# Down projections of the experts in two layers: operands split on the chip, three rounded products for each one

## The edit

The down weights of an expert are copied by ScalarE into a tile of the rounded format (`w2_high`), and VectorE writes what is left over the weights themselves (`w2.rounded`, the same memory in the rounded type). VectorE splits the hidden tiles in the same way. `down_tensor` does three rounded products for each float32 one. The high parts lie in memory that held the normed tokens; layer 0's first two `hid_high` and `hid_low` lie behind the split buffers. The loops of the engines call the new functions; VectorE's turn of the next expert's tokens is moved ahead, and two groups of the cross-attention's splits are moved behind the last experts' work. Layer 1's zeroing of `hid_long` moves into the branch that uses it.

```diff
+        def w2_scalar(self, act, ex, w2):
+            act.wait_ge(w2.landed, w2.value)
+            if ex >= 2:
+                self.wait(act, "down_mm", ex - 1)
+            for m in range(self.ht):
+                act.copy(self.w2_high[ex % 2][:, m, :], w2.view[:, m, :]).then_inc(self.raised("w2_high"), 1)
+
+        def w2_vector(self, dve, ex, w2):
+            for m in range(self.ht):
+                self.wait(dve, "w2_high", ex * self.ht + m + 1)
+                dve.tensor_tensor(w2.rounded[:, m, :], w2.view[:, m, :], self.w2_high[ex % 2][:, m, :],
+                                  ALU.subtract).then_inc(self.raised("w2_low"), 1)
+
+        def hidden_vector(self, dve, ex):
+            self.wait(dve, "hid", (ex + 1) * self.ht)
+            if ex >= 2:
+                self.wait(dve, "down_mm", ex - 1)
+            dve.tensor_copy(self.hid_high[ex % 2], self.hid[ex % 2]).then_inc(self.raised("hid_high"), 1)
+            self.wait(dve, "hid_high", ex + 1)
+            dve.tensor_tensor(self.hid_low[ex % 2], self.hid[ex % 2], self.hid_high[ex % 2],
+                              ALU.subtract).then_inc(self.raised("hid_low"), 1)
+
         def down_tensor(self, pe, ex, w2):
             if ex >= 2:
                 self.wait(pe, "out_a", ex - 1)
-            pe.wait_ge(w2.landed, w2.value)
-            self.wait(pe, "hid", (ex + 1) * self.ht)
+            self.wait(pe, "hid_low", ex + 1)
+            high, low, w_high = self.hid_high[ex % 2], self.hid_low[ex % 2], self.w2_high[ex % 2]
             for m in range(self.ht):
-                s = pe.matmul(banks[6 + ex % 2][:, :], self.hid[ex % 2][:, m, :], w2.view[:, m, :], start=(m == 0),
-                              stop=(m == self.ht - 1))
+                self.wait(pe, "w2_low", ex * self.ht + m + 1)
+                pe.matmul(banks[6 + ex % 2][:, :], high[:, m, :], w_high[:, m, :], start=(m == 0), stop=False)
+                pe.matmul(banks[6 + ex % 2][:, :], high[:, m, :], w2.rounded[:, m, :], start=False, stop=False)
+                s = pe.matmul(banks[6 + ex % 2][:, :], low[:, m, :], w_high[:, m, :], start=False, stop=(m == self.ht - 1))
             s.then_inc(self.raised("down_mm"), 1)
...
     def experts0_vector(dve):
...
+        moe0.rows_vector(dve, 0)
         for ex in range(E0):
-            moe0.rows_vector(dve, ex)
-            if ex == 3:
+            if ex + 1 < E0:
+                moe0.rows_vector(dve, ex + 1)
+            moe0.hidden_vector(dve, ex)
+            if ex < E0 - 1:
+                moe0.w2_vector(dve, ex, weights[f"e{ex}_w2"])
+            if ex == 2:
                 for s in x1.split_order[0:KT]:
                     x1.split_vector(dve, s)
+            if ex == E0 - 2:
+                moe0.w2_vector(dve, E0 - 1, weights[f"e{E0 - 1}_w2"])
...
     def experts0_scalar(act):
...
         for ex in range(E0):
             moe0.wait(act, "up_mm", ex + 1)
...
+            if ex == E0 - 1:
+                for s in x1.split_order[KT:2 * KT]:
+                    x1.split_scalar(act, s)
+            else:
+                moe0.w2_scalar(act, ex, weights[f"e{ex}_w2"])
             if ex:
                 moe0.out_scalar(act, ex - 1)
...
             if ex == E0 - 2:
-                for s in x1.split_order[KT:2 * KT]:
-                    x1.split_scalar(act, s)
+                moe0.w2_scalar(act, E0 - 1, weights[f"e{E0 - 1}_w2"])
...
     def experts1_vector(dve):
...
             if ex + 1 < E1:
                 moe1.rows_vector(dve, ex + 1)
+            moe1.hidden_vector(dve, ex)
+            if ex < E1 - 1:
+                moe1.w2_vector(dve, ex, expert_weights[3 * ex + 2])
+            if ex == E1 - 2:
+                moe1.w2_vector(dve, E1 - 1, expert_weights[3 * E1 - 1])
...
     def experts1_scalar(act):
...
+            if ex < E1 - 1:
+                moe1.w2_scalar(act, ex, expert_weights[3 * ex + 2])
             if ex:
                 moe1.out_scalar(act, ex - 1)
+            if ex == E1 - 2:
+                moe1.w2_scalar(act, E1 - 1, expert_weights[3 * E1 - 1])
```

More of the change, by code:

```diff
@@ L91, in build_program, with rounded @@
     x = sbuf("x_tok", [P, NT, DIM])
-    xn = sbuf("xn_tok", [P, NT, DIM])
-    xnT = sbuf("xnT", [P, KT, TOK])
+    def rounded(name, first, n):
+        with nc.sbuf_tensor(name + "_below", [P, first], F32) if first else ExitStack():
+            with nc.sbuf_tensor(name, [P, n], F32R) as t:
+                return t
+    normed_r = [rounded(f"normed_r{i}", i * NT * DIM, NT * DIM) for i in range(2)]
+    normed_long_r, normed_rest_r = rounded("normed_long_r", 0, HT1 * DIM), rounded("normed_rest_r", HT1 * DIM, HT1 * P)
+    normed = sbuf("normed", [P, 2 * NT * DIM])
+    xn = normed[:, 0:NT * DIM].rearrange("p (i d) -> p i d", i=NT)
+    xnT = normed[:, NT * DIM:].rearrange("p (k t) -> p k t", k=KT)
     cols = sbuf("cols", [P, NCOLS])
@@ L104, in build_program @@
     SPLIT_ARENA = (8 - (NW - SPLIT_SLOT)) * SLOT
-    with nc.sbuf_tensor("below_split", [P, SPLIT_SLOT * SLOT], F32):
-        with nc.sbuf_tensor("split", [P, 8, KT, DIM], F32R) as split:
-            pass
+    ARENA = 23424
+    split = rounded("split", SPLIT_SLOT * SLOT, 8 * SLOT)[:, :].rearrange("p (s k n) -> p s k n", s=8, k=KT)
+    SLOT1 = HT1 * DIM
+    wview_r = [rounded(f"slot{i}_r", i * SLOT, SLOT)[:, :].rearrange("p (k n) -> p k n", k=KT) for i in range(NW)]
+    SLOTS1_AT = [NW * SLOT + i * SLOT1 for i in range(3)] + [i * SLOT1 for i in range(NW * SLOT // SLOT1)]
+    slots1_r = [rounded(f"long_slot{i}_r", at, SLOT1)[:, :].rearrange("p (k n) -> p k n", k=HT1) for i, at in enumerate(SLOTS1_AT)]
+    HID0_AT, DOWN1_AT, HID1 = SPLIT_ARENA + 2 * SLOT, 11712, HT1 * P
+    hid0_r = [rounded(f"hid0_r{i}", NW * SLOT + HID0_AT + i * DIM, DIM) for i in range(4)]
+    w2_long_r = rounded("w2_long_r", NW * SLOT + DOWN1_AT, SLOT1)
+    hid1_r = [rounded(f"hid1_r{i}", NW * SLOT + DOWN1_AT + SLOT1 + i * HID1, HID1) for i in range(3)]
     wmem = sbuf("weights", [P, NW * SLOT])
@@ L110, in build_program @@
     wview = [w.rearrange("p (k n) -> p k n", k=KT) for w in wslot]
-    ARENA = 23424
     EXPERTS_END = ARENA - 4 * DIM - 3 * KT * CTX
@@ L206, in __init__ @@
         def __init__(self, slot, name, chunk, value):
-            self.slot, self.view, self.source = slot, wview[slot], A[name][chunk]
+            self.slot, self.view, self.rounded, self.source = slot, wview[slot], wview_r[slot], A[name][chunk]
             self.landed, self.value = weight_in[slot], value
@@ L427, in __init__ @@
             self.qT = L(self.tiles, TOK)
-            v1, kT1 = L(CTX // P, DIM), L(KT, CTX)
+            v1 = L(CTX // P, DIM)
+            self.kT1_at = L.at
+            kT1 = L(KT, CTX)
             self.qblk = [L(P) for _ in range(2)] if masked else []
@@ L1455, in build_program @@
         "bias_v", "scattered", "ids_in", "ids_f", "ids_mm", "ids_v", "rows_out", "tok_mm", "tok_v", "up_mm", "hid",
-        "silu", "down_mm", "out_a", "added")}
+        "silu", "w2_high", "w2_low", "hid_high", "hid_low", "down_mm", "out_a", "added")}
     gather_in = [sem(f"gather_in{i}") for i in range(4)]
@@ L1486, in __init__ @@
                            "rows_out": 16, "tok_mm": n, "tok_v": n, "up_mm": n * (1 if layer == 0 else 4),
-                           "hid": n * hidden_tiles, "silu": n * hidden_tiles * layer, "down_mm": n, "out_a": n,
+                           "hid": n * hidden_tiles, "silu": n * hidden_tiles * layer,
+                           "w2_high": n * hidden_tiles, "w2_low": n * hidden_tiles, "hid_high": n, "hid_low": n, "down_mm": n, "out_a": n,
                            "added": NT * chosen}
@@ L1700, in rows_vector, with down_layout @@
             dve.tensor_copy(self.tokT[ex % 2], blocks(banks[ex % 2][:, :], KT)).then_inc(self.raised("tok_v"), 1)
+        def down_layout(self, w2_high, hid_high, hid_low):
+            self.w2_high, self.hid_high, self.hid_low = w2_high, hid_high, hid_low
+        def w2_scalar(self, act, ex, w2):
[17 more added lines that the diff above has]
+                              ALU.subtract).then_inc(self.raised("hid_low"), 1)
         def down_tensor(self, pe, ex, w2):
@@ L1943, in build_program @@
     moe0.rest_semaphores()
+    assert x1.kT1_at == HID0_AT
+    moe0.down_layout([blocks(z[:, :], HT0) for z in normed_r], [blocks(z[:, :], HT0) for z in hid0_r[0:2]],
+                     [blocks(z[:, :], HT0) for z in hid0_r[2:4]])
     SH_DOWN = (7, 4, 5, 6)
@@ L2121, in experts0_scalar @@
         moe0.if_over(act, rest)
+        act.wait_ge(sh_pool.sem, sh_pool.at(NT))
+        act.wait_ge(sh_mm.sem, sh_mm.at(KT + NT))
         for ex in range(E0):
@@ L2491, in build_program @@
     L = Layout()
-    SLOT1 = HT1 * DIM
     slots1 = [L(SLOT1) for _ in range(3)] + [wmem[:, i * SLOT1:(i + 1) * SLOT1] for i in range(NW * SLOT // SLOT1)]
@@ L2501, in build_program @@
     expert_silu = [EXPERTS_L(3 * P) for _ in range(3)]
+    REST1 = EXPERTS_L.at
     moe1.rest_layout(EXPERTS_L)
```

(23 more changed lines are left out.)

## What the kernel has to compute

```python
# layer 0
h = gelu(einsum('bsd,edh->besh', an, re_w1) + re_b1)
routed = einsum('bse,besh,ehd->bsd', gates, h, re_w2) + einsum('bse,ed->bsd', gates, re_b2)
# layer 1
h = einsum('td,edh->teh', xf, w1) + b1
g = einsum('td,edh->teh', xf, w3) + b3
y = einsum('teh,ehd,te->td', silu(h) * g, w2, cw) + cw @ b2
```

## Where the time went without the edit

| what | value |
|---|---|
| median of 3 runs | 1964.44 us (1964.02 to 1966.61) |
| profiled execution, its own time | 1969.93 us |
| its span | 1968.1 us |
| granted TensorE clock, mean | 0.971 |
| PE busy | 1840.4 us, 94% of the span, 10722 records |
| PEld (weight loads) busy | 1249.7 us, 63% |
| DVE busy | 680.9 us, 35% |
| ACT busy | 560.0 us, 28% |
| POOL busy | 217.5 us, 11% |
| DMA | 247.27 MB, mean 126 GB/s |

### Its profile

How to read it: one execution, slowest core, us unless ns; L and a number is a source line. 1 busy time by engine, 2 the same in 40 slices (tenths; PEclk the granted TensorE clock), 3 DMA queues, 4 the chain that set the end, 5 groups by cost and what they waited for, 6 DMA issues and landing times.

```text
span 1968.1 us, 26646 instructions
## 1 busy us (share of the span) xinstructions
PE 1840.4 (94%) x10722; PEld 1249.7 (63%) x10722; DVE 680.9 (35%) x1653; ACT 560.0 (28%) x1255; POOL 217.5 (11%) x309
## 2 busy tenths in 40 slices
PE   5999999999999999899999978999898999999995
PEld 3677777777646445546777745777545544788883
DVE  4243353343344665321000155555425311111111
ACT  2333343333203226212222334444325100111110
POOL 0000000000004232321111031111001110000001
PEclk8999999999999999899999999999899999999998
DMA  5011021011311011209999730102212400777772
GB/s 199 22 44 43 22 86 43 22 43 65 129 64 44 22 44 44 108 26 327 353 348 358 250 95 33 49 33 92 108 43 86 156 23 17 287 307 307 307 292 85
DMA packets 44824, 247.27 MB, mean 126 GB/s; under 512 B 5929, under 2 KB 6433, under 8 KB 21904
## 3 DMA queue, kind: packets, MB, share of 16 engines
q1 hardware_dynamic: 31776, 215.32, 29.2%
q0 software_dynamic: 6000, 17.58, 2.8%
q10 hardware_dynamic: 6912, 12.52, 1.7%
HBM read 229.83 MB, written 15.57 MB: 125 GB/s over the span
## 4 chain that ended last, share of the span: by engine, by line
PE 84%; DVE 6%; issue 5%; DMA 2%; POOL 2%; ACT 1%; POOLq 0%; DVEq 0%; SPq 0%; ACTq 0%
PE bank L224 26%; PE bank L566 25%; PE bank L1708 10%; PE bank L230 8%; PE bank L708 3%; PE bank L736 3%; PE bank L2583 2%; PE bank L662 2%; PE bank L655 2%; PE bank L1693 1%; POOL ids L1622 1%; DVE norm_small L289 1%; PE bank L1236 1%; DVE x_tok L1757 0%; PE bank L1259 0%
## 5 line engine op out<-in xcount | busy, mean ns | idle before, releaser
L566 PE MATMUL bank<-split 128*128 128x512 f32 x2208 | 547.5, 400 | 24.1 <-DVE split L539 12.1
L566 PEld LDWEIGHTS bank<-split 128*128 128x128 f32 x2208 | 406.3, 189 | 154.5 <-issue 31.6
L224 PE MATMUL bank<-xnT,weights 128*128 128x512 f32 (+1 forms) x592 | 248.5, 580 | 4.7 <-DVE xnT L898 3.1
L224 PEld LDWEIGHTS bank<-arena,weights 128*128 128x128 f32 x1984 | 230.8, 192 | 29.7 <-issue 29.7
L224 PE MATMUL bank<-arena,weights 128*128 128x128 f32 (+1 forms) x1984 | 239.8, 280 | 3.2 <-DVE arena L1700 1.8
L224 PEld LDWEIGHTS bank<-xnT,weights 128*128 128x128 f32 x592 | 114.3, 195 | 132.8 <-issue 124.9
L1708 PE MATMUL bank<-weights,arena 128*128 128x512 f32 x368 | 164.4, 592 | 0.0
L230 PE MATMUL bank<-weights,arena 128*128 128x512 f32 x288 | 136.7, 626 | 7.3 <-ACT arena L2466 5.3
L1708 PEld LDWEIGHTS bank<-weights,arena 128*128 128x128 f32 x368 | 66.9, 190 | 69.3 <-issue 69.3
L2696 DVE SCALAR_TENSOR_TENSOR arena<-bank,cols,arena 128x128 f32<-128x128 f32 x96 | 30.5, 349 | 214.4 <-PE bank L224 213.5
L1700 DVE COPY arena<-bank 128x512 f32<-128x512 f32 x47 | 32.5, 691 | 201.9 <-PE bank L1693 201.4
(11 more groups left out here) (286 smaller groups left out, 1914.0 us busy)
## 6 DMA issues: line engine op xcount, KB each, us to landing
weights<-in_L_ffn_re_w SPq DMA_DIRECT2D x62, 1024.0 KB, 8.4
weights<-in_L_w SPq DMA_DIRECT2D x20, 1408.0 KB, 11.9
arena<-in_ctxT SPq DMA_DIRECT2D x24, 1024.0 KB, 4.9
arena<-in_L_w SPq DMA_DIRECT2D x12, 1408.0 KB, 8.6
weights<-in_L_w_full SPq DMA_DIRECT2D x10, 1280.0 KB, 9.4
expert_out<-arena ACTq DMA_DIRECT2D x47, 256.0 KB, 8.3
weights<-in_L_ffn_sw SPq DMA_DIRECT2D x9, 1024.0 KB, 5.0
arena<-in_L_w_full SPq DMA_DIRECT2D x6, 1280.0 KB, 9.5
```

Of the source, the lines that this page charges most:

```text
L224: s = pe.matmul(out, w[:, k, j0:j0 + m], rhs(k), start=(k == 0), stop=(k == KT - 1))
L566: s = pe.matmul(bank[:, :], still, moving, start=(n == 0), stop=(n == len(order) - 1))
```

## Measured

Faster: a run takes 1.7% less time than it did.

The changed kernel takes 1931.53 us (median of 4 runs, 1926.89 to 1932.7) against 1964.28 us before (4 runs): 32.75 us less. The ratio is 0.9826, with a 95% interval of 0.9809 to 0.9844.

A forecast was written before the change was run, and what follows sets the result against it. TensorE was taken to bound both expert loops: 32 us less there (18 in layer 0, 14 in layer 1), cut by loop ends and layer 0's transfers to 28 to 30 us, giving 1935 us, range 1924 to 1948.

The forecast's parts named there:

- The main cause: Both expert loops: TensorE bounds, and three rounded products per float32 down product take 32 us off it.
- The gain per product: Down projection: 0.858 us a float32 product against 0.71 us for three rounded ones, 0.147 us gained on each of 220.
- The added work: Splits on mostly idle ScalarE and VectorE, VectorE about 4.7 us of a 6.85 us period; parts should be ready in time.
- the floor of the transfers: Layer 0's loop: transfers allow about 7.07 us an expert, not 6.85; fully bound, 11 us gained there instead of 18.
- The strongest way to a slower kernel: Late down weights hold ScalarE, then TensorE: 1.2 us in each of 31 experts, near 1970 us; chance of slower 0.04.
- The ends: Ends of the expert loops: expected to cost a microsecond or two.

## Looking back

### Why the prediction was right

It forecast 1935 us within 1924 to 1948, and 1931.5 us was measured. The mechanism was right; that the total came within 4 us is in part luck, since three of its terms were off and offset each other.

The main cause held. One down product of 128x128 by 128x512 takes TensorE 0.858 us as a float32 matmul and 0.69 us as three rounded ones at 0.23 us each, and TensorE bounds both expert loops. The period fell from 7.44 to 6.78 us in layer 0 and from 16.31 to 15.29 us in layer 1. With all the splitting kept and only the float32 products put back, the kernel took 1965.3 us, a ratio of 0.9988 (0.9971 to 1.0005) to the kernel before: the shorter products are the whole gain. Three rounded products are cheaper than one float32 product by about a fifth. The Trainium skill says in "FP8 and Floating Point Precision", section "TensorE Precision Notes", that true FP32 takes four passes through the array; the traces roughly agree, as 0.858 us is 3.7 times the 0.23 us of one rounded product.

The gain per product was a little undersized. It was put at 0.147 us, from a group of rounded products of the key projection (0.238 us each); 7.44 - 6.78 = 0.66 us over four products is 0.165 us, and 1.02 us over six is 0.17 us. The group that it was read from follows a float32 product, and its first record holds the engine for about 0.4 us (the first two weight loads start at 1125.69 and 1126.12 us). Another group in the trace of before (start us, duration us, group, count) shows the pace without that:

```profile
118.62 5.70 PE L566 MATMUL bank<-split 128*128 128x512 f32 x24
```

Less a last tail of 0.39 us this is 0.231 us each, as in the changed kernel's down projection, and would have given 0.165 us. For 220 products 0.165 us is 36 us; in the profiles both loops together got shorter by 35.7 us (19.3 and 17.8 us, less the 1.4 us by which layer 1's first expert had run longer before at a lower granted clock), where 32 us was forecast.

The added work was rightly taken as free. VectorE's busy time in a stretch of 130 us of layer 0's loop rose from 11.75 to 81 us, and TensorE waited for none of it there. VectorE was put at 4.7 us of a period and took 4.2. With rounded products but only two experts of each layer split, the periods were the same, 6.78 and 15.28 us.

The step that failed is the floor of the transfers, for which the prediction took off a little of the gain. It took the share of 0.95 at 351 GB/s for 95% of what the transfers can do, and so 7.07 us as about the shortest period in layer 0. The changed kernel runs at 6.78 us with 387 GB/s, and TensorE does not wait for them. The trace of before already had slices of 2.5 us at 418 GB/s in this loop. With two rounded products instead of three, the transfers did become the limit, at 6.22 us and 418 GB/s. The share says how much of the time a packet was under way, not how much faster packets could go. The Trainium skill's "DMA: Bandwidth & Descriptors", section "Specifications", gives a fabric ceiling of 435 GB/s and a limit of about 358 GB/s for one core's HBM traffic; the first agrees with 418 GB/s, the second is passed by 387 and 418 GB/s here, with one core at work, and the measured rates decide.

The strongest way to a slower kernel that the prediction named, late down weights that hold up ScalarE and through it TensorE, did not come about. Even with two rounded products instead of three, what TensorE waited for were the up weights.

The ends were put at a microsecond or two, and cost about 4 us in the profiles: 2.2 us between the loops and 1.8 us at the tail. Most of it goes with the last store of each loop, whose gather started 4.6 and 4.3 us after its issue instead of 2.7 us; the cause of that is not shown. So 35.7 us in the loops became 31.6 us in the profiles, and the medians differ by 32.75 us, about a microsecond more, which is within the spread of the runs. Two errors, the gain too small and the transfers too slow, pulled the same way; the ends pulled back.

### What to carry to other kernels

Where TensorE bounds, price a float32 matmul against its rounded parts from the trace's own pace, and look at whether the splits fit into the idle time of the engines that make them; here the operands were wanted one expert later, and the splits cost the loops nothing. Take the pace from the middle of a run of products, not from a group that begins at a change of format. A DMA share of 0.95 was no floor here: read GB/s, and ask which rate the trace has shown elsewhere. An experiment that changes results ahead of a data-dependent branch can change which code runs, so leave the values before a router alone or compare loops only.

### What had not been expected of the hardware

The rate of the transfers in layer 0's loop rose by a fifth while their share rose by 7%: 351 GB/s at 0.95 before, 387 GB/s at 1.00 in the changed kernel, and 418 GB/s at 1.02 with two rounded products instead of three, with the same mix of weight loads, gathers and stores. And loading a rounded 128x128 weight takes as long as a float32 one (189 and 192 ns), but stays hidden behind products of 0.23 us.
